# Expert rows summed in DRAM by accumulating scatters, shared down products first

## What was changed

The rows stored to DRAM become one for each pair, 257 values long: the normed token and its weight for that expert. The weights are computed ahead of the experts. VectorE multiplies a tile's down product by the gathered weight. GpSimd scatters it with an add to a DRAM tensor that already holds the residual plus the shared product; padding goes to 128 spare rows, and each scatter waits for the one before. All eight shared down products run ahead of the experts. One DRAM to DRAM copy writes the output. Six buffers hold gathered rows instead of three, and the first gathers are issued up to six tiles ahead.

```diff
+    XRING = 2 * RING
+    XW = D + 1
...
-    xn_dram = nc.dram_tensor("normed_tokens", (T, D), F32, kind="Internal").ap()
-    y_dram = nc.dram_tensor("expert_rows", (K * T, D), F32, kind="Internal").ap()
+    xn_dram = nc.dram_tensor("weighed_tokens", (K * T, XW), F32, kind="Internal").ap()
+    sum_dram = nc.dram_tensor("summed_rows", (T + P, D), F32, kind="Internal").ap()
...
-        xg = [sb(f"xg{u}", [P, D]) for u in range(RING)]
+        ctx_flat = ctx_sb[:, :, :, :].rearrange("p b c d -> p (b c d)")
+        xg = ([sb(f"xg{u}", [P, XW])[:, :] for u in range(XRING - 2)]
+              + [ctx_flat[:, SC * T + u * XW:SC * T + (u + 1) * XW] for u in range(2)])
...
+            rows = xn_dram.rearrange("(b l k) d -> b l k d", l=L, k=K)
             for b in range(B):
                 sp.wait_ge(xn2_ready, b + 1)
-                sp.dma_start(xn_dram[b * L:(b + 1) * L, :], xn2[:, b, :]).then_inc(xn2_stored, 16)
+                for k in range(K):
+                    sp.dma_start(rows[b, :, k, 0:D], xn2[:, b, :]).then_inc(xn2_stored, 16)
+            sp.wait_ge(weights_ready, 1)
+            for k in range(K):
+                sp.dma_start(rows[:, :, k, D:D + 1].rearrange("b l d -> l b d"),
+                             g_w[:, k, :].unsqueeze(2),
+                             allow_slow_non_contiguous=True).then_inc(weights_stored, 16)
+            for b in range(B):
+                sp.wait_ge(x3_ready, b + 1)
+                sp.dma_start(sum_dram[b * L:(b + 1) * L, :], x3[:, b, :]).then_inc(x3_stored, 16)
 
             for u in range(RING):
                 sp.wait_ge(put[u], 16 * len(range(u, TILES, RING)))
-            yv = y_dram.rearrange("(b l k) d -> l b k d", l=L, k=K)
-            for b in range(B):
-                sp.dma_start(y_back[:, b, :, :], yv[:, b, :, :]).then_inc(y_landed[b], 16)
-            for b in range(B):
-                if b < B - 2:
-                    sp.wait_ge(res_ready, b + 1)
-                else:
-                    sp.wait_ge(last_res_ready, b - (B - 2) + 1)
-                sp.dma_start(out[b, :, :], res[:, b, :]).then_inc(out_stored, 16)
-            sp.wait_ge(out_stored, 16 * B)
+            sp.dma_start(out.rearrange("b l d -> (b l) d"), sum_dram[0:T, :]).then_inc(out_stored, 16)
+            sp.wait_ge(out_stored, 16)
...
+            nc.gpsimd.iota(spare_row[:, :], [[0, 1]], base=T, channel_multiplier=1,
+                           allow_small_or_imprecise_dtypes=True).then_inc(consts_ready, 1)
...
             def gather(i):
-                if i >= RING:
-                    pool.wait_ge(xgT_ps, i - RING + 1)
-                pool.indirect_dma_start(out=xg[i % RING][:, :], out_offset=None, in_=xn_dram[:, :],
+                pool.indirect_dma_start(out=xg[i % XRING], out_offset=None, in_=xn_dram[:, :],
                                         in_offset=bass.IndirectOffsetOnAxis(ap=get_at[:, i:i + 1], axis=0)
-                                        ).then_inc(got[i % RING], 16)
-
-            def scatter(i):
+                                        ).then_inc(got[i % XRING], 16)
+
+            def scatter_add(i):
                 pool.wait_ge(y_ready, i + 1)
-
-                pool.indirect_dma_start(out=y_dram[:, :],
+                if i == 0:
+                    pool.wait_ge(x3_stored, 16 * B)
+                else:
+                    pool.wait_ge(put[(i - 1) % RING], 16 * ((i - 1) // RING + 1))
+                pool.indirect_dma_start(out=sum_dram[:, :],
                                         out_offset=bass.IndirectOffsetOnAxis(ap=put_at[:, i:i + 1], axis=0),
-                                        in_=y_sb[i % RING][:, :], in_offset=None, bounds_check=K * T - 1,
-                                        oob_is_err=False).then_inc(put[i % RING], 16)
...
+            for i in range(RING, XRING):
+                gather(i)
             for i in range(TILES):
-                if i + RING <= LAST:
-                    gather(i + RING)
-                scatter(i)
-
-            for b in range(B - 2):
-                pool.wait_ge(y0_added, b + 1)
-                pool.wait_ge(y1_scaled, b + 1)
-                nc.gpsimd.tensor_tensor(res[:, b, :], x3[:, b, :], y_w[:, b, :], ALU.add).then_inc(res_ready, 1)
+                scatter_add(i)
+                if i + XRING <= LAST:
+                    gather(i + XRING)
...
-            for b in range(1, EARLY_DOWN):
+            for b in range(1, B):
...
-            for b in range(EARLY_DOWN, B):
-                shared_down(b)
...
+                if n == SC:
+                    act.wait_ge(top_ready, 1)
+                    ge = g_exp[:, :, :].rearrange("p b e -> p (b e)")
+                    nc.scalar.activation(ge, ge, ACT.Exp).then_inc(g_exp_ready, 1)
...
+            link(V.tensor_copy(put_half[:, :], t_row[:, :]))
+            V.tensor_scalar(get_at[:, :], put_half[:, :], float(K * T - 1), None, ALU.min)
+            link(V.tensor_scalar(put_half[:, :], put_half[:, :], K.bit_length() - 1, None, ALU.logical_shift_right))
+            V.tensor_scalar(put_at[:, :], put_half[:, :], spare_row[:, :], None, ALU.min).then_inc(rows_ready, 1)
...
             def take_down(i, u, x, turn):
                 dve.wait_ge(down_ps, i + 1)
                 if not (isinstance(turn, int) and turn == 0):
                     dve.wait_ge(put[u], 16 * turn)
-                V.tensor_copy(y_sb[u][:, :], bank(Y_BANK, P, D)).then_inc(y_ready, 1)
+                V.tensor_scalar(y_sb[u][:, :], bank(Y_BANK, P, D), xg[x][:, D:D + 1], None, ALU.mult).then_inc(y_ready, 1)
...
-                    b, pause = divmod(m * E + e, 4)
-                    if pause == 3 and b < EARLY_DOWN - len(DOWN_BANK):
+                    b, pause = divmod(m * E + e, 2)
+                    if pause == 1 and b < B - len(DOWN_BANK):
                         add_shared(b)
+            for b in range(B - len(DOWN_BANK), B):
                 add_shared(b)
...
-            for b in range(0, 2):
-                add_first(b).then_inc(y0_added, 1)
...
-                V.tensor_tensor(res[:, b, :], x3[:, b, :], y_w[:, b, :], ALU.add).then_inc(last_res_ready, 1)
```

More of the change, by code:

```diff
@@ L168, in build @@
         put_at = sb("put_at", [P, TILES], U32)
-        get_half = sb("get_half", [P, TILES], U32)
+        put_half = sb("put_half", [P, TILES], U32)
+        spare_row = sb("spare_row", [P, 1])
         get_at = sb("get_at", [P, TILES], U32)
@@ L177, in build @@
         shT = ctx_sb[:, :, :, :].rearrange("p b c d -> p (b c d)")[:, 0:SC * T].rearrange("p (c t) -> p c t", c=SC)
-        xg = [sb(f"xg{u}", [P, D]) for u in range(RING)]
+        ctx_flat = ctx_sb[:, :, :, :].rearrange("p b c d -> p (b c d)")
+        xg = ([sb(f"xg{u}", [P, XW])[:, :] for u in range(XRING - 2)]
+              + [ctx_flat[:, SC * T + u * XW:SC * T + (u + 1) * XW] for u in range(2)])
         hid = sb("hid", [P, IPAD])
         x3 = x_all
-        y_back = wg_sb[0:L, :, :, :].rearrange("p e c i -> p (e c i)")[:, 0:B * K * D].rearrange("p (b k d) -> p b k d", b=B, k=K)
-        y_w = wu_sb[0:L, :, :, :].rearrange("p e c i -> p (e c i)")[:, 0:B * D].rearrange("p (b d) -> p b d", b=B)
-        res = xn2
         ps = stack.enter_context(nc.psum_tensor("ps", [P, 8, BANK], F32))
@@ L279, in build @@
         weights_ready = sem("weights_ready")
+        weights_stored = sem("weights_stored")
         sw_split = sem("sw_split")
@@ L284, in build @@
         sh_hid_ready = sem("sh_hid_ready")
-        got = [sem(f"got{u}") for u in range(RING)]
+        got = [sem(f"got{u}") for u in range(XRING)]
         put = [sem(f"put{u}") for u in range(RING)]
@@ L305, in build @@
         x3_ready = sem("x3_ready")
[L306 to L310, removed]
+        x3_stored = sem("x3_stored")
         out_stored = sem("out_stored")
@@ L321, in build @@
         POOL_GATES = 3
-        EARLY_DOWN = 5
-        N_CONST = 11
+        assert STEP == XRING
+        N_CONST = 12
         block = stack.enter_context(nc.Block())
@@ L467, in gather @@
             def gather(i):
-                if i >= RING:
-                    pool.wait_ge(xgT_ps, i - RING + 1)
-                pool.indirect_dma_start(out=xg[i % RING][:, :], out_offset=None, in_=xn_dram[:, :],
+                pool.indirect_dma_start(out=xg[i % XRING], out_offset=None, in_=xn_dram[:, :],
                                         in_offset=bass.IndirectOffsetOnAxis(ap=get_at[:, i:i + 1], axis=0)
-                                        ).then_inc(got[i % RING], 16)
-            def scatter(i):
+                                        ).then_inc(got[i % XRING], 16)
+            def scatter_add(i):
                 pool.wait_ge(y_ready, i + 1)
-                pool.indirect_dma_start(out=y_dram[:, :],
+                if i == 0:
[3 more added lines that the diff above has]
+                pool.indirect_dma_start(out=sum_dram[:, :],
                                         out_offset=bass.IndirectOffsetOnAxis(ap=put_at[:, i:i + 1], axis=0),
```

(53 more changed lines are left out.)

## The program it belongs to

```python
scores = softmax(xf @ gate_w.T)                  # xf: 896 x 256, 8 experts
topw, topi = top_k(scores, 2)
topw = topw / topw.sum(-1, keepdims=True)
eo = einsum('eti,eih->eth', silu(xf @ wg[e]) * (xf @ wu[e]), wd)     # inner size 352
y = einsum('te,eth->th', wdense, eo)             # two experts of each token, weighed
shared = (silu(xf @ swg) * (xf @ swu)) @ swd     # inner size 704
x = x + y + shared
```

## Baseline

| what | value |
| --- | --- |
| median of 3 runs | 286.62 us (285.56 to 287.63) |
| profiled execution's own time | within the three above; not told apart |
| its span | 289.0 us |
| PE busy | 254.9 us, 88% |
| DVE busy | 170.8 us, 59% |
| ACT busy | 112.4 us, 39% |
| POOL busy | 99.3 us, 34% |
| DMA, hardware queue q1 | 19.04 MB |
| DMA, software queue q0 | 4.59 MB |

### Profiler output for the unedited kernel

One profiled execution on the slowest core, in us unless ns is written; L12 is line 12 of the kernel. 1 busy time (PEld: TensorE's weight loads), 2 busy tenths in 40 slices (PEclk: granted clock), 3 DMA queues, 4 the chain that ended last, 5 costly groups with the idle time before them and its releaser, 6 DMA issues.

```text
span 289.0 us, 4909 instructions
## 1 busy us (share of the span) xinstructions
PE 254.9 (88%) x1678; PEld 215.1 (74%) x1679; DVE 170.8 (59%) x353; ACT 112.4 (39%) x217; POOL 99.3 (34%) x123
## 2 busy tenths in 40 slices
PE   0999899999999999999896955998999999889970
PEld 0876768878797887999685734687999899878740
DVE  6346384856749484543699799644555445444425
ACT  1442734526262542631442990042333333233222
POOL 4030650020202012021457893005555545443333
PEclk9999999999999999999999995699999999999997
DMA  6989999300000000000000100002121212221085
GB/s 177 231 262 343 339 336 345 117 3 16 2 16 3 16 16 2 18 0 16 19 0 0 57 0 18 0 0 70 51 67 71 71 54 63 57 49 21 0 228 153
DMA packets 18547, 23.90 MB, mean 83 GB/s; under 512 B 2143, under 2 KB 15999, under 8 KB 18528
## 3 DMA queue, kind: packets, MB, share of 16 engines
q1 hardware_dynamic: 16512, 19.04, 22.2%
q0 software_dynamic: 2016, 4.59, 5.4%
HBM read 19.96 MB, written 4.59 MB: 85 GB/s over the span
## 4 chain that ended last, share of the span: by engine, by line
PE 63%; DVE 18%; DMA 12%; issue 3%; SPq 1%; ACT 1%; POOL 0%; DVEq 0%; POOLq 0%; ACTq 0%
PE ps L515 12%; PE ps L870 11%; PE ps L716 7%; PE ps L891 7%; PE ps L649 7%; DMA xg<-normed_tokens,get_at 7%; DVE wu_lo L1313 5%; PE ps L604 4%; PE ps L629 4%; PE ps L844 4%; DMA x_all<-in_x 3%; PE ps L672 2%; DMA wg_sb<-expert_rows 2%; PE ps L578 2%; DVE attn_both L1264 2%
## 5 line engine op out<-in xcount | busy, mean ns | idle before, releaser
L477 POOL DMA_INDIRECT expert_rows<-y_sb,put_at x21 | 21.3, 1016 | 54.3 <-DVE y_sb L1303 54.3
L413 POOL TENSOR_SCALAR ln_rstd<-ln_mv 112x1 f32<-112x1 f32 (+2 forms) x11 | 2.5, 226 | 92.4 <-DVE ln_mv L1114 92.4
L844 PE MATMUL ps<-swd_sb,ctx_sb 128*112 128x256 f32 (+1 forms) x96 | 28.1, 446 | 6.4 <-DVE x_all L1307 6.4
L649 PEld LDWEIGHTS ps<-vals,attn_both 112*112 112x112 f32 x256 | 28.3, 178 | 4.5 <-issue 2.7
L844 PEld LDWEIGHTS ps<-swd_sb,ctx_sb 128*112 128x112 f32 (+1 forms) x96 | 18.3, 204 | 15.4 <-DVE x_all L1307 6.8
L992 ACT ACTIVATE attn_both<-attn_both 112x896 f32<-112x896 f32 x16 | 15.2, 950 | 35.0 <-DVE attn_both L1166 34.8
L649 PE MATMUL ps<-vals,attn_both 112*112 112x17 f32 x256 | 28.8, 245 | 0.0
L470 POOL DMA_INDIRECT xg<-normed_tokens,get_at x21 | 21.8, 1040 | 8.5 <-PE ps L515 4.0
L1287 DVE TENSOR_TENSOR hid<-ps,g_silu 128x352 f32<-128x352 f32 x21 | 11.0, 524 | 20.4 <-PE ps L870 20.4
L1155 DVE TENSOR_TENSOR keys<-ps,head_mask 128x448 f32<-128x448 f32 x8 | 5.0, 624 | 29.5 <-PE ps L616 29.5
L939 ACT ACTIVATE hidT_hi<-ps 128x384 fp32r<-128x384 f32 x21 | 10.3, 491 | 25.8 <-PE ps L515 25.8
(11 more groups left out here) (173 smaller groups left out, 604.2 us busy)
## 6 DMA issues: line engine op xcount, KB each, us to landing
wg_sb<-in_L_ffn_wg SPq DMA_DIRECT2D x8, 352.0 KB, 5.5
wu_sb<-in_L_ffn_wu SPq DMA_DIRECT2D x8, 352.0 KB, 5.7
ctx_sb<-in_ctx SPq DMA_DIRECT2D x8, 256.0 KB
wd_sb<-in_L_ffn_wd SPq DMA_DIRECT2D x8, 256.0 KB, 5.8
wg_sb<-expert_rows SPq DMA_DIRECT2D x8, 224.0 KB, 5.7
ctx_sb<-in_ctx SPq DMA_DIRECT2D x8, 119.0 KB
normed_tokens<-xn SPq DMA_DIRECT2D x8, 112.0 KB, 1.8
out<-xn SPq DMA_DIRECT2D x8, 112.0 KB, 2.1
```

Of the source, the lines that this page charges most:

```text
L477: pool.indirect_dma_start(out=y_dram[:, :], out_offset=bass.IndirectOffsetOnAxis(ap=put_at[:, i:i + 1], axis=0), in_=y_sb[i % RING][:, :], ...
L649: last = mm(bank(M1, L, DH + 1, h * (DH + 1)), probsT[:, h, :], vals[:, b % 2, :], start=True, stop=True)
L844: last = mm(bank(DOWN_BANK[b % len(DOWN_BANK)], L, D), shT[0:w, c, b * L:(b + 1) * L], swd_sb[0:w, c, :], start=c == 0, stop=c == SC - 1)
```

## Timing with the edit

Change in run time: +4.3%.

| what | before | changed |
| --- | --- | --- |
| median of 4 runs | 286.85 us | 299.42 us (296.63 to 300.97) |
| span of the profiled execution (its own time) | 289.0 us | 299.2 us (300.97 us) |
| PE busy | 254.9 us | 252.9 us |
| POOL busy | 99.3 us | 108.5 us |
| software DMA queue | 2,016 packets | 4,032 packets |

The changed kernel takes 1.0432 times as long, 95% interval 1.0356 to 1.0508: slower. Ratios here are taken over the runs of the faster of the program's two states, so they can differ by up to 1% from the quotient of two medians.

A forecast was written before the change was run, and what follows sets the result against it. The prediction took the tensor engine to bound the kernel while experts run, with vector-engine weight splits ahead and the last scatter, loads, adds and stores behind; +6.7 - 2.9 - 6.5 gave -2.7 us, some 283.9 us, range 277 to 297.

The forecast's parts named there:

- The step that failed: Behind the last rows: one scatter-add, 3.3 us from ready rows to landing plus 1 us for its turn behind the scatter before.
- the strongest way to the other side: Expert tiles: each scatter-add waits for the previous landing; at 4.4 us against 3.7 a tile, scatters set the pace.
- The rival: Chained scatter-adds set the experts' pace: 21 tiles lose 0.6 us each, about 296 us; slower by over 1% had chance 0.33.
- The start of the experts: Ahead of the experts: four shared products instead of two behind the fourth split, starting 1.5 us later; experts 6.7 us later.
- Six row buffers: During the experts: six buffers for gathered rows take away TensorE's waits on gathers, 2.9 us.
- The end: From the last copied rows to the end: 17.3 us become one scatter-add and one DRAM copy, about 10.8 us, saving 6.5.

## Review

### Why the prediction was wrong

**The main cause.** Each scatter that adds must wait until the one before has landed, and an adding scatter lands 3.8 us after its issue, where a plain one took 2.3 to 2.4 us. With 0.75 us from the released wait to the start, the loop is 4.52 us for a tile, longer than the 3.56 us that TensorE needs. Three buffers hold copied rows, so the loop reaches back: up to the tenth tile the rows are copied every 3.5 to 3.7 us, from then on every 4.3 to 4.7 us. With the add left out and the wait kept, the scatters follow each other every 3.54 us and the kernel takes 278.63 us instead of 299.42 us. With the add kept and two sums, so that two scatters are in flight, it takes 278.23 us. So it takes both, the longer landing and the wait for the one scatter before. Between the changed kernel and the add-less one, the time from the first to the last start of a scatter differs by 19.7 us (90.4 against 70.7 us), and what follows the last start by another 1.1 us.

**The step that failed.** The prediction counted one scatter-add behind the last rows, with "1 us for its turn behind the scatter before", and let the stage of the experts run at its own pace. In the changed kernel the last rows were ready at 281.45 us and their scatter started at 290.35 us: 8.9 us, where before the change it took 0.8 us. The prediction named the loop that overtakes the tile as the strongest way to the other side and put it at 4.4 us a tile; 4.52 us was measured. It should have been the likeliest case. The trace of before had the terms: 2.8 us from ready rows to landing against tiles of 3.56 us without a wait leaves 0.7 us for what an add costs. An operation with no row in the trace had less margin than its own unknown. The rival was also under-priced. The prediction took 0.6 us times 21, 12.6 us, though its own 4.4 less 3.7 us is 0.7 us, which gives 14.7 us and some 299 us; that this is near the measured time is luck, since other terms were off as well. And the tile was taken as 3.7 us, a pace that had waits on gathers in it, which the same change removes. Against 3.54 us the loop loses 0.98 us a tile, near 20 us.

**The start of the experts**, forecast 6.7 us later, came 5.6 us later, and its parts were different. As forecast, four of the shared products stood behind the fourth split of the up weights. The prediction had them start 1.5 us later than the two of before and take 5.2 us longer, largely at the low clock. They started 3.7 us later (180.09 against 176.38 us) and took 1.9 us longer. They ran faster because the sums came early enough that TensorE worked on between 172 and 174 us, at a granted clock of 1.00, where in the kernel before it had idled for 6.4 us and the clock was 0.50. What came late was VectorE: its splits of the up weights began at 168.53 us instead of 162.45 us. Before them, four small operations had taken 1.7 to 2.0 us each while GpSimd ran its splits, and six new weight operations had come in. TensorE waited 6.2 us for VectorE and then ran the next 12 matmuls of the shared part in 4.85 us at a granted clock of 0.50. With three of the eight down products left out the first expert product started 2.45 us earlier and the time did not move (300.26 us). With GpSimd's splits held back, those four operations took 0.17 to 0.51 us again, but one later split of VectorE took 10.68 us instead of 0.88 us, and the time stayed (299.75 us).

The small operations stop while a split of GpSimd runs; they do not merely slow down: one of them began at 149.75 us, just after GpSimd's split had begun at 149.71, and ended at 151.57 us, when that split, 1.82 us long, was over. The Trainium skill says the same in SBUF — State Buffer, section Who interferes with whom: some VectorE forms share a pair of ports with GpSimd, and whichever of the two comes first holds it for its whole instruction. The trace agrees for the small operations. The 10.68 us go further: there one operation of VectorE waited through six splits of GpSimd, one behind another, so the price is not always that of one instruction. Holding one engine's work back only chose which instruction pays.

**Six row buffers**, forecast 2.9 us, gave 8 us: the term was mis-sized by taking TensorE's waits on gathers at their own length. With six buffers on the kernel before, and its scatters ahead of its gathers as in the change, the stretch from the first to the last copied rows fell from 77.8 to 69.7 us and the kernel took 0.9743 of the time (0.9652 to 0.9834). The intervals between copied rows, up to 5.2 us before, were never above 3.7 us. That a late gather holds back the transposes, the copies and the products behind them is how we read this; the buffers and the new order were not run apart.

**The end** was mis-sized the safe way: from the moment when the last rows are copied to the end, the add-less kernel takes 8.8 us, against 17.3 us before; 10.8 us was forecast. The copy in DRAM takes 5.0 us to land, not 6.

So with the add left out, the removed waits and the shorter end pay off at 278.63 us. In the changed kernel they are spent. Its span is 10.2 us longer than before: +5.6 us at the start, about -8 for the buffers, about -8.4 for the end, and some 21 us for the chain of scatters. The 21 us are read against the add-less kernel: from the first gate product to the last copied rows 12.0 us, and behind them 8.9 us.

**What stays open.** The price of each part of VectorE's late start was not separated: holding the splits back moved the wait. Why the adding scatter takes 1.4 us more to land is not known. Its instruction on GpSimd grew from 1.0 to 1.6 us, and the software queue's packets doubled, yet with two in flight neither set the time. The last five of the 21 tiles hold padding alone, as their scatters moved no bytes once padding was dropped. Their five links, from 272.58 us to the copy of the output at 293.9 us, could be left out only if the kernel knew how many tiles are filled; no run tried it.

On the rule that makes the wait needed, the Trainium skill says in DMA: Bandwidth & Descriptors, section Rules for kernel authors, that an accumulating DMA reads its destination and writes it later, and that another access of the same bytes must wait for its semaphore. No run here left that wait out on one sum.

### What to carry to other kernels

When a change puts transfers one behind another, compare the whole loop, from the released wait to the landing, with the pace that the stage will have once the change's own gains are in it. Ask for the unknown part's price against that margin before anything else. If the loop is too long, split the destination so that two transfers are in flight, as long as merging the parts costs less than the chain; here that merge was not timed. A wait for a buffer can cost more than its own length: 2.9 us of waits on gathers went together with 8 us of stretch. And count what stands in the chain: five of 21 links here carried nothing that the output needs.

### What the runs showed of the hardware

- An indirect scatter of 128 rows of 1 KB that adds in DRAM landed in 3.8 us, a plain one in 2.4 us; the instruction took 1.59 us on GpSimd against 0.99 us. Two adding ones in flight landed in 3.8 us each. An adding one whose rows were all dropped by the bound landed in 2.7 us.
- One DRAM to DRAM copy of 896 KB took 4.9 to 5.0 us to land.
- A VectorE operation on 112x16 values took 1.7 to 1.8 us beside a GpSimd split and 0.17 us without; one split of 128x704 took 10.68 us instead of 0.88 us beside six splits of GpSimd in a row.
- Leaving work out can cost what it saves: without three of the shared products TensorE waited 6.7 us and ran the next 12 matmuls in 3.90 us, at a granted clock of 0.50, instead of 2.14 us.
